# GpSimd scales the layernorm-2 rows; routing and statistics change place; expert registers are loaded step by step

**Trace summary.** The page is one execution under the profiler, slowest core; times in us unless marked ns, Lnnn a source line. Parts: engine busy times, 40 slices in busy tenths (PEclk is TensorE's granted clock), DMA queues, the critical chain, the costliest instruction groups (busy, mean ns, idle before and its releaser), DMA issues.

```text
span 717.6 us, 11694 instructions
## 1 busy us (share of the span) xinstructions
PE 643.6 (90%) x3104; PEld 499.8 (70%) x3105; DVE 365.1 (51%) x953; ACT 218.3 (30%) x478; POOL 372.7 (52%) x504
## 2 busy tenths in 40 slices
PE   6799899799989988526999999999999999999995
PEld 3376667467656765424888788888888888888884
DVE  3467637964795579685643333333333333333331
ACT  2133624262435344452221122221212222122220
POOL 3204411375346625787676656555555555555553
PEclk9999999999999999757999999999999999999998
DMA  5229960032212111213454454434444444444432
GB/s 191 74 96 316 360 205 30 30 98 103 67 44 75 67 52 52 82 59 89 110 133 94 79 85 84 86 71 75 79 73 79 70 81 71 73 81 69 82 48 38
DMA packets 53530, 67.29 MB, mean 94 GB/s; under 512 B 8588, under 2 KB 44308, under 8 KB 53368
## 3 DMA queue, kind: packets, MB, share of 16 engines
q0 software_dynamic: 16704, 27.11, 20.6%
q1 hardware_dynamic: 36792, 39.76, 17.8%
HBM read 43.65 MB, written 23.21 MB: 93 GB/s over the span
## 4 chain that ended last, share of the span: by engine, by line
PE 57%; DVE 14%; POOL 13%; issue 8%; DMA 5%; ACT 2%; POOLq 0%; DVEq 0%; SPq 0%; ACTq 0%
PE sc L1525 23%; PE po L1545 7%; PE pmisc L1545 7%; POOL rows_hbm L516 6%; PE sc L1416 4%; PE tp L1536 4%; PE po L1354 3%; DMA out_dram<-y_sb,place_i 3%; PE sc L1339 3%; DVE work L921 2%; PE tp L1515 2%; DVE stats L857 2%; PE tp L1367 1%; DMA rows_hbm<-h_rows,slot_i 1%; DVE h L956 1%
## 5 line engine op out<-in xcount | busy, mean ns | idle before, releaser
L1525 PE MATMUL sc<-high,hinT 128*128 x568 | 197.4, 408 | 1.9 <-POOL low L543 1.9
L619 POOL DMA_INDIRECT out_dram<-y_sb,place_i x71 | 113.0, 1592 | 95.5 <-DVE y_sb L1211 65.1
L1525 PEld LDWEIGHTS sc<-high,hinT 128*128 128x128 f32 x568 | 107.7, 190 | 25.4 <-issue 2.3
L1200 DVE TENSOR_TENSOR fused<-act_sb,sc 128x512 f32<-128x512 f32 x71 | 48.8, 687 | 139.7 <-PE sc L1525 137.3
L1525 PE MATMUL sc<-low,hinT 128*128 x284 | 112.9, 397 | 0.0
L818 ACT COPY fusedT<-tp 128x512 f32<-128x512 f32 x71 | 41.7, 587 | 231.8 <-PE tp L1536 231.8
L607 POOL DMA_INDIRECT gb_rows<-gb_hbm,place_i x71 | 71.4, 1006 | 59.7 <-POOL place_i L602 55.2
L1354 PE MATMUL po<-work 128*128 128x256 f32 x288 | 73.5, 404 | 14.4 <-DVE h L944 14.0
L1354 PEld LDWEIGHTS po<-work 128*128 128x128 f32 x288 | 55.9, 200 | 30.2 <-DVE h L944 21.6
L516 POOL DMA_INDIRECT rows_hbm<-h_rows,slot_i x64 | 64.3, 1005 | 19.3 <-issue 15.4
L1545 PE MATMUL po<-down_sb,fusedT 128*128 x288 | 69.8, 386 | 2.6 <-issue 1.3
(11 more groups left out here) (211 smaller groups left out, 935.4 us busy)
## 6 DMA issues: line engine op xcount, KB each, us to landing
hin<-rows_hbm SPq DMA_DIRECT2D x71, 129.5 KB, 2.1
work<-in_L_attn_x_dram SPq DMA_DIRECT2D x4, 1024.0 KB, 8.2
xr<-in_L_attn_x_dram SPq DMA_DIRECT2D x32, 128.0 KB, 2.4
out_dram<-h SPq DMA_DIRECT2D x32, 128.0 KB, 1.7
raw<-n_kernel_gating_EDF_dram SPq DMA_DIRECT2D x8, 512.0 KB, 5.0
raw<-L_ffn_kernel_up_EDF_dram SPq DMA_DIRECT2D x8, 512.0 KB, 6.0
down_sb<-ffn_kernel_down_EFD_dram SPq DMA_DIRECT2D x8, 512.0 KB, 7.1
work<-in_L_wmod_dram SPq DMA_DIRECT2D x1, 1536.0 KB, 10.2
```

Source lines behind the costliest of these rows:

```text
L619: pool.indirect_dma_start(out=out_rows, out_offset=bass.IndirectOffsetOnAxis(ap=place_i[:, n, 0:1], axis=0), in_=y_sb[:, n, :], in_offset= ...
L1200: dve.tensor_tensor(fused[:, par, :], act_sb[:, par, :], sc[1][:, par * F:(par + 1) * F], ALU.mult).then_inc(fused_made, 1)
L1525: mm = pe.matmul(sc[w][:, par * F:(par + 1) * F], hinT[:, par, x_low, c * P:(c + 1) * P], rhs, start=(c == 0 and not x_low and not w_low), ...
```

**Starting point.**

- median of 3 runs: 719.83 us (718.13 to 720.34)
- profiled execution, its own time: 719.4 us
- its span in the profile: 717.6 us
- mean granted TensorE clock: 0.963
- busy: TensorE, its weight load: 643.6 us (90%), 499.8 us (70%)
- busy: VectorE, ScalarE, GpSimd: 365.1 us (51%), 218.3 us (30%), 372.7 us (52%)
- chain that ended last: PE 57%, DVE 14%, POOL 13%, issue 8%, DMA 5%, ACT 2%
- first expert matmul: at 330.04 us

**Reference program.**

```python
h = _layernorm(x, axis=-1) * (1 + ca) + sa
x = x + ga * _L0_attn_ref(h, L0_attn_W)      # scores: upper triangle, 0 -> -9e15
h = _layernorm(x, axis=-1) * (1 + cb) + sb
x = x + gb * _L0_ffn_ref(h, router, gating, up, down)   # 8 experts, top 2, F = 512
```

**Modification.**

`scaled` of VectorE is gone; GpSimd does its operation in `modulate_h2`, now one position earlier. `ln_stats` of the next batch moves from position 3 to the head of batches 1 and 2, and `route_slots` from position 4 to the head of the next batch (position 5 in the last). The two choices run in positions 2 and 3, the ranks in position 4. The scatters of the first choice are all issued in one piece at the head of a batch, and in two pieces of four in the last batch. TensorE loads three expert registers at the head of a loop of four tiles, and then one in each further step.

```diff
-LAST_SEND = {5: range(0, 2), 6: range(2, 5), 7: range(5, 8)}
+LAST_SEND = {6: range(0, 4), 7: range(4, 8)}
...
             def inverse_deviation(b, pos):
                 pool.wait_ge(veps2_made, nth(b, NT, pos))
-                pool.tensor_tensor(rstd2[:, pos:pos + 1], veps2[:, pos:pos + 1],
-                                   minus_half[:, 0:1], ALU.pow).then_inc(rstd2_made, 1)
+                passed()
+                link(pool.tensor_tensor(rstd2[:, pos:pos + 1], veps2[:, pos:pos + 1], minus_half[:, 0:1], ALU.pow))
             def modulate_h2(b, pos):
-                pool.wait_ge(xn2_made, nth(b, NT, pos))
+                pool.wait_ge(x1_stored[pos % 2], b * (8 * NT) + 16 * (pos // 2 + 1) + 16)
                 passed()
-                link(pool.tensor_tensor(h2[:, ORDER[pos], :], h2[:, ORDER[pos], :], mod_row(b, 2), ALU.mult))
-                pool.tensor_tensor(h2[:, ORDER[pos], :], h2[:, ORDER[pos], :], mod_row(b, 1), ALU.add
-                                   ).then_inc(h2_made, 1)
+                row = h2[:, ORDER[pos], :]
+                link(pool.tensor_scalar(row, row, mv2[:, pos, 0:1], rstd2[:, pos:pos + 1], ALU.subtract, ALU.mult))
+                link(pool.tensor_tensor(row, row, mod_row(b, 2), ALU.mult))
+                pool.tensor_tensor(row, row, mod_row(b, 1), ALU.add).then_inc(h2_made, 1)
...
                 if not first:
-                    if b >= 2:
-                        send_rows(b - 2, 0, range(0, 4))
-                    modulate_h2(b - 1, NT - 2)
                     inverse_deviation(b - 1, NT - 1)
                     modulate_h2(b - 1, NT - 1)
                     if b >= 2:
-                        send_rows(b - 2, 0, range(4, NT))
+                        send_rows(b - 2, 0, range(NT))
                         send_rows(b - 2, 1, range(NT))
                         all_sent(b - 2)
...
-                    if k >= 3:
-                        modulate_h2(b, k - 3)
+                    if k >= 2:
+                        modulate_h2(b, k - 2)
                     inverse_deviation(b, k - 1)
-                    if k == 4 and not last:
+                    if k == (4 if first else 1) and not last:
                         pool.wait_ge(veps_made, nth(b + 1, 1, 0))
...
-            def scaled(b, pos):
-                dve.wait_ge(rstd2_made, nth(b, NT, pos))
-                dve.wait_ge(x1_stored[pos % 2], b * (8 * NT) + 16 * (pos // 2 + 1) + 16)
-                dve.tensor_scalar(h2[:, ORDER[pos], :], h2[:, ORDER[pos], :], mv2[:, pos, 0:1], rstd2[:, pos:pos + 1],
-                                  ALU.subtract, ALU.mult).then_inc(xn2_made, 1)
...
                 if not first:
-                    scaled(b - 1, NT - 2)
                     residual(b - 1, NT - 1)
+                if b >= 2:
+                    route_slots(b - 2, b - 1)
                 dve.wait_ge(sc_full[1], nth(b, SC_USES, 2))
                 dve.tensor_copy(qT[:, 1, :], sc[1][:, :]).then_inc(sc_free[1], 1)
-                if not first:
-                    scaled(b - 1, NT - 1)
+                if not first and not last:
+                    ln_stats(b + 1)
                 mask(b, 0)
...
-                    if k >= 3:
-                        scaled(b, k - 3)
                     residual(b, k - 1)
                     normaliser(b, k)
-                    if k == 2 and not first:
-                        for c in range(2):
-                            route_choice(b - 1, c)
-                    if k == 3 and not last:
+                    if k == 3 and first:
                         ln_stats(b + 1)
-                    if k == 4 and not first:
+                    if k in (2, 3) and not first:
+                        route_choice(b - 1, k - 2)
+                    if k == 4 and last:
+                        low_part(2)
+                    if k == 5 and last:
                         route_slots(b - 1, b)
-                        if last:
-                            low_part(2)
-                    if k == 5 and last:
+                    if k == 6 and last:
                         first_tiles(0)
-                    if k == 6 and last:
+                    if k == 7 and last:
                         first_tiles(1)
-                    if k == 7 and last:
-                        low_part(3)
-                scaled(b, NT - 3)
...
-            scaled(B - 1, NT - 2)
             residual(B - 1, NT - 1)
-            scaled(B - 1, NT - 1)
+            low_part(3)
             low_part(4)
...
-                    if k == 3 and not first:
+                    if k == 4 and not first:
                         ranks(b - 1, b, last)
...
             with pe.Fori(3, LOOPS) as i:
-                experts = experts_of(UN * i, UN + 2)
+                experts = list(experts_of(UN * i, 3))
                 for u in range(UN):
+                    if u > 0:
+                        experts += experts_of(UN * i + u + 2, 1)
                     down(UN * i + u, u % 2, experts[u])
                     ahead(UN * i + u + 1, u + 1, experts[u + 2], 16 * i + 16 * ((u + 3) // UN + 1))
```

More of the change, by code:

```diff
@@ L104, in main_uses @@
             misc.append(("pm", k))
-        if k == 3:
+        if k == 4:
             misc.append("rank")
@@ L293, in build @@
         x1_made, x1_stored = sem("x1_made"), [sem(f"x1_stored{n}") for n in range(2)]
-        veps2_made, rstd2_made = sem("veps2_made"), sem("rstd2_made")
-        xn2_made, h2_made = sem("xn2_made"), sem("h2_made")
+        veps2_made = sem("veps2_made")
+        h2_made = sem("h2_made")
         h2_rows_made = sem("h2_rows_made")
@@ L577, in batch @@
                         send_rows(b - 1, 0, LAST_SEND[k])
-                modulate_h2(b, NT - 3)
+                modulate_h2(b, NT - 2)
                 if last:
-                    modulate_h2(b, NT - 2)
                     inverse_deviation(b, NT - 1)
@@ L768, in batch @@
                         h2T_out(b, b, k - (NT - OWN_H))
-                    if k == 3 and not first:
+                    if k == 4 and not first:
                         ranks_out(b, last)
-                    if k in (1, 3) and not first:
-                        route_exp(b - 1, k // 2)
+                    if k in (1, 4) and not first:
+                        route_exp(b - 1, k // 4)
                     if k >= 5 and not last:
```

**Estimate beforehand.** TensorE was taken to bound attention except where it waits for VectorE, GpSimd its end, and TensorE the expert loop: 719.8 - 12.5 + 0.7 + 2 - 1.5 = 708.5, said as 709.5 us, between 703.5 and 716.

**Outcome.** Run time went down by 1.1%.

The changed kernel took 710.65 us (median of 4, 710.01 to 713.36) against 719.56 us for the kernel before in the same comparison: a ratio of 0.9886, interval 0.9855 to 0.9916. The profiled execution took 711.12 us, its span is 709.3 us.

The account below looks back on a forecast made before the run.

Parts of the forecast that it names:

- TensorE is held by waits for the residual, and they fall away: Attention, 60 to 300 us: TensorE stood 14.0 us, 14 times, for the residual; the change removes VectorE work ahead of it.
- a wait taken away is often met by the next: Whole kernel: the reason given for saying 709.5 us where the terms sum to 708.5.
- 12.5 us less in the attention: Attention: waits taken back, 4 us each in batches 1 and 2, 1 in batch 0, 3.5 in batch 3.
- 0.7 back in batch 1: Head of batch 1: statistics of 3.4 us push the first mask from 103.42 to about 104.1, a loss of 0.7 us.
- The late input: Batch 1: the next input lands only near 100.4 us, behind the expert weights, so the statistics delay the first mask.
- VectorE's relief in batch 0: Batch 0 of attention: 1 us of TensorE's waits taken back.
- the scaling, the statistics and the choices as independent terms: VectorE ahead of the residual: scaling 0.41 us, statistics 2.71 and 0.64, both choices some 3.6, moved to the head or split.
- About 2 us back on GpSimd: End of attention: a scaling of 0.75 us per row and three more scatters, less waits that fall away, lose about 2 us.
- three more of them behind the fifth position: End of attention on GpSimd: three more scatters behind the fifth position, 1.27 us each.
- 1.5 us from the registers: Expert loop: fewer register loads at the head save up to 0.21 us in 14 rounds, taken as 1.5 us.
- The strongest counter-case named: GpSimd's scaling at 1.5 us and more delays transposes and scatters, and register loads stall TensorE: 724 us; chance of slower 0.09.
- The 14 us that single register loads were to cost: Expert loop, within the counter-case: single register loads stall TensorE by 0.2 us in each step, 14 us in all.

**Why the total was right, and several of its terms were not.**

The kernel went from 719.56 to 710.65 us. There are two causes. The larger is in the expert loop: expert registers loaded one by one in place of six in a piece removed a starved head from each round of four tiles. With that edit alone the kernel took 714.57 us for 720.09, and the expert stage 383.4 us for 387.6. The other is in the attention: VectorE's work in batches 1 to 3 was cut and spread, so that the last attention product ended 10.2 us earlier (286.73 us for 296.91). But 7.2 us of these were lost again in the handover to the experts, on GpSimd, so that the attention side is worth some 3 us. By the runs it is 0.4% (ratios to the kernel before of 0.9886 and 0.9926), and there the intervals just touch (0.9855 to 0.9916 and 0.9909 to 0.9944).

- **TensorE is held by waits for the residual, and they fall away.** Right in kind, wrong in amount. These waits fell from 14.0 to 8.1 us. The prediction spoke of 5, 5 and 6 us of them in batches 1, 2 and 3, more than the 14.0 us hold; the trace has 4.1, 3.4 and 4.6 us, and 0.9, 1.8 and 4.3 in the changed kernel. In exchange TensorE's waits for the choices rose from 1.9 to 4.8 us and those for the sums from 2.2 to 3.5, as the prediction feared when it said that a wait taken away is often met by the next. In all TensorE stood 4.4 us less ahead of the last product (20.9 us for 25.3).
- **The clock, which the prediction put at nothing.** The other 5.9 us of the attention's gain are in TensorE's busy time. Of these 4.7 lie in batches 2 and 3, at a higher granted clock: 1.00 for 0.98 in batch 2 and 0.96 for 0.93 in batch 3. In batch 3 it stood as long as before (7.9 and 8.0 us), and nearly all of the 2.4 us gained there are busy time. A wait can slow the matmuls behind it: in batch 2 of the kernel before, behind a wait of 2.27 us the clock was 0.73 and then 0.70, and twelve matmuls took 4.28 us where twelve take 2.86 at full clock. Which wait does so is not fixed by the code: with the registers alone changed, and so the same attention, the equal wait in batch 2 did no harm and that in batch 1 did (4.43 us for the twelve).
- **12.5 us less in the attention, 0.7 back in batch 1.** That makes 11.8; measured 10.2. Batches 1 and 2 gave 8.5 together, as the 4 each that were taken, but by the two routes above and not by these waits alone, which is luck. Batch 3 gave 2.4 and not 3.5. The late input was seen rightly: the first mask of batch 1 began at 104.17 us, against 104.1 said. But statistics in the head cost 2.1 us and not 0.7, against the same kernel with the statistics put back, since the sums and their product stand behind the mask. VectorE's relief in batch 0 brought 1.5 us where 1 was said.
- **Which parts gain.** The prediction added the scaling, the statistics and the choices as independent terms. They are not. With the scaling moved alone attention ended 3.7 us earlier, with all but the scaling (and with the head's scatters in two pieces, as before) 2.4 us, with everything 10.2. One reason is shown: without the scaling's move VectorE waits 2.46 us for a store in the head of batch 1, the next input is issued 2.5 us later, TensorE then stands 2.73 us, and its clock is 0.50 for some 6 us. The scatters hang on it too: all sixteen in one piece behind the last row work only while that row does not need VectorE. With the scaling put back and the scatters left so, the kernel took 723.26 us. Not every microsecond of the interplay is placed by a run.
- **About 2 us back on GpSimd.** Wrong in size, and the largest miss: 7.2 us, of which GpSimd's part, to the last transposes, was 6.4. The scaling was estimated at 0.75 us for a row like its neighbours; it took 1.24 us, and in one kernel 2.31 us beside VectorE's split of the weights. That is 1.5 us on the three rows behind the last product. With these three scalings left out the kernel took 707.27 us, the first expert matmul came 5.7 us earlier, and the handover was 34.5 us against 33.1 before and 40.4 in the changed kernel. So they make most of the loss, and this chain is what the expert stage waits for. The rest no run places; the scatters are a likely part. The prediction counted three more of them behind the fifth position, where the change moves two. Five in place of three now lie behind the last product, and two of these took 1.37 and 1.85 us for 0.96 while VectorE split weights. With the first scatter one position later, GpSimd's chain started only 1.9 us earlier under an attention 10.2 us shorter. No run moved these scatters alone, so what an earlier start would bring is open. The Trainium skill, in "GPSIMD Engine Reference", section "Engine selection", expects a one-input elementwise operation on GpSimd at roughly line rate. Here a scaling with one tile as input and two per-row scalars took three times VectorE's 0.41 us, and the measurement decides.
- **1.5 us from the registers.** Wrong in size: 4.2 us with that edit alone. The prediction counted one gap of 0.21 us in a round of four tiles. The kernel before had two, 5.40 and 5.28 us where 5.19 is the pace. 14 x 0.30 is 4.2 already. The stage gained 1.2 us more in the changed kernel, 1.1 of them within its first thirteen tiles, and no run shows why.

The forecast of 709.5 us was close in part by luck: an attention gain taken 1.6 us too large and a loss taken 5.2 us too small were offset by an expert gain taken 3.9 us too small. 1.6 + 5.2 - 3.9 is 2.9 us, of which rounding the forecast up took 1. The strongest counter-case named was half real: a slow scaling on GpSimd held up the last rows, and the handover lost its 7.2 us. The 14 us that single register loads were to cost did not come, as the loop kept an even pace of 5.19 us.

**What to carry to other kernels.**

Moves that each free the same engine do not add: the scaling alone made this kernel 0.2% slower, the other moves brought nothing over the registers, and both together some 0.4% more than the registers, with intervals that touch. Price an operation on another engine by a row of the same operation form there, not by a neighbour of the same shape, and then look where that engine's chain is alone on the path, here behind the last product. In a hardware loop, look at the distance between equal instructions over a whole round. Between 400 and 700 us the list of TensorE's matmul waits showed 0.8 us and that of its weight loads 7.5 us; the distance gave 0.30 us a round, and it was 4 us over the stage.

**What the runs showed of the hardware.**

- TensorE's granted clock fell from 1.00 to 0.50 (2.4 to 1.2 GHz) after waits of 2.73 and 4.25 us, and stayed there for some 6 and 3 us; after a wait of 1.95 us it did not fall. In the kernel before it fell to about 0.7 after one of 2.27 us, and in another batch a wait of 2.27 us left it at 1.00. In a second kernel with the same attention code the two batches changed roles (4.43 and 2.86 us for the same twelve matmuls), so the length of the wait alone does not tell.
- GpSimd and VectorE slow each other when VectorE subtracts two tiles in on-chip memory. In the kernel before GpSimd's multiply took 1.54 us where it takes 0.72 without it. The Trainium skill, "SBUF — State Buffer", section "Who interferes with whom", says that a VectorE instruction with two inputs there contends with a GpSimd instruction that reads there. The traces agree, and show it both ways: in the changed kernel, where three subtractions on GpSimd (9.05 us) lay beside five on VectorE, the five took 12.25 us, and 7.96 us in the kernel before, where they overlapped less. One of them takes 1.22 us where GpSimd runs no such operation.
- Six register loads in a piece ahead of the first matmul of a round cost TensorE some 0.3 us in the round; the same loads spread over it, three at its head and one in each further tile, cost none that the 5.19 us show.
